# First LSTM sweep: gate o's projected inputs copied out by ScalarE, the rest by VectorE, with two stores for a pair of steps

**Trace summary.** One profiled execution on the slowest core, in us unless ns is written; L12 is line 12 of the kernel. 1 busy time (PEld: TensorE's weight loads), 2 busy tenths in 40 slices (PEclk: granted clock), 3 DMA queues, 4 the chain that ended last, 5 costly groups with the idle time before them and its releaser, 6 DMA issues.

```text
span 2402.6 us, 46078 instructions
## 1 busy us (share of the span) xinstructions
PE 2094.8 (87%) x14220; PEld 1687.2 (70%) x14220; DVE 1617.1 (67%) x4262; ACT 1177.4 (49%) x3155; POOL 160.3 (7%) x185
## 2 busy tenths in 40 slices
PE   4678989999999999999899899988888888888734
PEld 3457876666666666666687788878877887888623
DVE  6756888777777777777277677755565565655684
ACT  2354435555555555555232566655554554555615
POOL 3233001000000000000000000000000000000060
PEclk9789998999999999999999999999999999999975
DMA  4222220010010110100332122233333332334103
GB/s 111 72 75 70 95 96 26 26 31 24 29 31 24 31 31 22 31 28 26 110 97 65 52 119 103 119 103 118 112 94 102 113 117 85 111 111 119 60 7 100
DMA packets 100568, 173.79 MB, mean 72 GB/s; under 512 B 7901, under 2 KB 74779, under 8 KB 100221
## 3 DMA queue, kind: packets, MB, share of 16 engines
q1 hardware_dynamic: 70538, 86.80, 11.3%
q10 hardware_dynamic: 28240, 81.21, 10.9%
q0 software_dynamic: 1744, 5.21, 0.7%
HBM read 114.63 MB, written 58.56 MB: 72 GB/s over the span
## 4 chain that ended last, share of the span: by engine, by line
PE 51%; DVE 18%; ACT 9%; issue 8%; ACTq 2%; DMA 2%; DVEq 1%; POOL 0%; SPq 0%; POOLq 0%
PE psum L626 25%; PE psum L779 8%; PE psum L621 7%; PE psum L736 4%; DVE scr L1579 3%; DVE scr L1577 3%; ACT scr L1047 2%; ACT scr L1055 2%; DVE scr L1575 2%; DMA out_dram<-wq 2%; DVE scr L1371 2%; DVE bufB L1497 1%; DVE bufB L1581 1%; ACTq L1066 1%; ACT scr L1014 1%
## 5 line engine op out<-in xcount | busy, mean ns | idle before, releaser
L626 PE MATMUL psum<-halves,counts 128*128 128x512 f32 x2401 | 759.8, 423 | 16.2 <-ACT counts L952 16.2
L1396 DVE TENSOR_TENSOR wx<-rs_buf 128x392 bf16<-128x392 bf16 (+1 forms) x1568 | 545.0, 390 | 212.2 <-PE psum L621 208.4
L779 PE MATMUL psum<-bufB,wx 128*128 x4800 | 602.0, 282 | 81.8 <-DVE bufB L1581 72.8
L779 PEld LDWEIGHTS psum<-bufB,wx 128*128 128x128 f32 x4800 | 563.7, 193 | 120.0 <-issue 109.1
L952 ACT ACTIVATE counts<-psum 128x392 fp32r<-128x392 f32 x784 | 390.3, 498 | 359.1 <-PE psum L621 357.7
L626 PEld LDWEIGHTS psum<-halves,counts 128*128 128x128 f32 x2401 | 393.7, 189 | 65.9 <-ACT counts L952 21.8
L621 PEld LDWEIGHTS psum<-wx 128*128 128x128 bf16 x3136 | 170.8, 99 | 199.0 <-issue 192.0
L621 PE MATMUL psum<-wx 128*128 128x98 bf16 x3136 | 284.8, 213 | 4.0 <-DVE wx L1396 2.9
L1581 DVE TENSOR_TENSOR bufB<-scr 128x125 f32 (+1 forms) x300 | 87.1, 290 | 146.6 <-ACT scr L1055 146.6
L736 PE MATMUL psum<-bufA,wx 128*128 (+1 forms) x800 | 180.1, 376 | 3.1 <-POOL rs_buf L487 3.1
L1055 ACT ACTIVATE scr<-scr 128x125 f32<-128x125 f32 x300 | 92.2, 307 | 172.1 <-DVE scr L1579 172.1
(11 more groups left out here) (249 smaller groups left out, 2232.9 us busy)
## 6 DMA issues: line engine op xcount, KB each, us to landing
bufA<-gates_of_x ACTq DMA_DIRECT2D x144, 500.0 KB, 3.4
gates_of_x<-bufB SPq DMA_DIRECT2D x24, 1000.0 KB, 3.9
x_times_eps_plus_sums<-scr SPq DMA_DIRECT2D x50, 128.0 KB, 1.7
sums_by_feature<-scr SPq DMA_DIRECT2D x50, 128.0 KB, 1.9
scr<-x_times_eps_plus_sums SPq DMA_DIRECT2D x49, 128.0 KB, 2.0
wx<-in_x_dram SPq DMA_DIRECT2D x25, 250.0 KB
x_plus_mix<-wx SPq DMA_DIRECT2D x25, 250.0 KB, 4.7
bufB<-x_plus_mix SPq DMA_DIRECT2D x25, 250.0 KB, 2.7
```

Source lines behind the costliest of these rows:

```text
L626: return mm(psum[:, 3 + v, :], cnt[v][:, hi, :], xhl[:, hi, :, :].rearrange("p s d -> p (s d)"), start=(hi == 0), stop=(hi == NT - 1))
L779: return mm(gate_half(u, m, gate), whhv[:, k, (2 * gate + m) * P:(2 * gate + m + 1) * P], h, start=False, stop=(k == 1), skip_group_check= ...
L1396: last = tt(to, tab2[:, 0:k_, :].unsqueeze(1).broadcast_to([P, PER // 2, k_, 2]), keysT[v][:, part_, g0:g0 + PER // 2, :].unsqueeze(2).bro ...
```

**Old kernel.**

| What | Value |
|---|---|
| Time, median of 3 runs | 2405.26 us (2391.13 to 2406.4) |
| Profiled execution: its time / its span | 2404.46 us / 2402.6 us |
| First sweep's loop, 1345 to 1565 us: PE, DVE, ACT busy, of 220.00 us | 213.21, 157.09, 137.66 us |
| Granted TensorE clock there, as a share of full speed | 1.00 |
| Copy out of a projected half gate on DVE (L1497), 192 of them | 474 ns |
| ACT, one activation of 128x250 read from psum, in the later sweeps (L1047) | 367 ns |
| ACT table loads of 1283 ns in the loop's window | 11 |
| Store of a pair's projected inputs, 1000 KB: issue to landing | 3.9 us |

**Task.**

```python
x_proj = jnp.einsum('btd,gd->btg', x, W_ih) + b_ih + b_hh
def step(carry, xp):
    h, c = carry
    gates = xp + h @ W_hh.T
    i, f, g, o = jnp.split(gates, 4, axis=-1)
    c = jax.nn.sigmoid(f) * c + jax.nn.sigmoid(i) * jnp.tanh(g)
    h = jax.nn.sigmoid(o) * jnp.tanh(c)
    return ((h, c), h)
```

**Modification.** ScalarE copies out the two halves of gate o at the end of each pair, behind the tanh of the cell of its second step, as an Identity with the bias. VectorE copies the other six. The store of a pair is cut in two: gates i, f and g (3/4 of the columns) wait for VectorE, gate o for ScalarE. TensorE waits for ScalarE's count before gate o. The first pair's copies stay on VectorE. The rest of the diff (a semaphore `zero_v` in the place of two) touches other stages and only shares one counter there.

```diff
                 for v in (1, 0):
-                    sp.wait_ge(S["kept_v"], 16 * i + (24 - 8 * v))
-                    sp.dma_start(pre_d[ds(4 * i + (4 - 2 * v), 2), :, :].rearrange("t p n -> p t n"),
-                                 pre_out[v].rearrange("p s g c j -> p s (g c j)")).then_inc(S[f"pre_st{v}"], 16)
+                    sp.wait_ge(S["kept_v"], 12 * i + (18 - 6 * v))
+                    sp.dma_start(pre_d[ds(4 * i + (4 - 2 * v), 2), :, 0:3 * HC].rearrange("t p n -> p t n"),
+                                 pre_out[v][:, :, 0:3, :, :].rearrange("p s g c j -> p s (g c j)")).then_inc(S[f"pre_st{v}"], 16)
+                    sp.wait_ge(S["kept_a"], 4 * i + (6 - 2 * v))
+                    sp.dma_start(pre_d[ds(4 * i + (4 - 2 * v), 2), :, 3 * HC:4 * HC].rearrange("t p n -> p t n"),
+                                 pre_out[v][:, :, 3:4, :, :].rearrange("p s g c j -> p s (g c j)")).then_inc(S[f"pre_st{v}"], 16)
...
                 for n_, (g, done) in enumerate(zip(GATE_ORDER, ("i_mm", "g_mm", "f_mm", "o_mm"))):
-                    pe.wait_ge(S["kept_v"], 8 * p + (2 * n_ + 2))
+                    pe.wait_ge(S["kept_v"], 6 * p + min(2 * n_ + 2, 6))
+                    if g == 3:
+                        pe.wait_ge(S["kept_a"], 2 * p + 2)
                     recur(v, s, g, S[done])
...
                 for v in range(2):
                     for s in range(2):
                         time_step(act.snap(4 * i + (2 * v + s + 1)), v, s)
+                    act.wait_ge(S[f"pre_st{1 - v}"], 32 * i + 1)
+                    act.wait_ge(S["pre_mm"], 8 * i + (4 * v + 8))
+                    for c in range(2):
+                        fn(pre_out[1 - v][:, :, 3, 1 - c, :], psum[:, 4 * (1 - v) + 3, c * HC:(c + 1) * HC].rearrange("p (s j) -> p s j", s=2),
+                           ACT.Identity, bias=bias_c[:, 6 + c:7 + c]).then_inc(S["kept_a"], 1)
...
                 leave(2 * p + 2, 1)
-                for m in (3, 6, 7):
-                    keep(p + 1, w, m)
+                keep(p + 1, w, 3)
```

More of the change, by code:

```diff
@@ L233, in build @@
             "xt_ps", "xt_A", "k_ps", "k_min", "k_exp", "k_v", "m_mm", "ks_ps", "m_z",
-            "rz_v", "ctx_sb", "ctx_z", "ctx_ps", "ctx_v", "mg_ps", "mg_sb",
+            "ctx_sb", "zero_v", "ctx_ps", "ctx_v", "mg_ps", "mg_sb",
             "q_ps", "q_neg", "q_act", "q_v", "nd_ps", "nd_v", "pj_ps", "pj_act", "mix_st0", "mix_st1", "x2_ld0", "x2_ld1",
@@ L240, in build @@
             "st_v", "g_mm", "i_mm", "f_mm", "o_mm", "si_act", "tg_act", "sf_act", "so_act", "prod_v", "c_v", "th_act", "h_v",
-            "sw_d", "sw_v", "cnt_mm", "cnt_z", "flag_v", "w_low", "pre_mm", "kept_v", "pre_st0", "pre_st1", "pre_ld0", "pre_ld1",
+            "sw_d", "sw_v", "cnt_mm", "cnt_z", "flag_v", "w_low", "pre_mm", "kept_v", "kept_a", "pre_st0", "pre_st1", "pre_ld0", "pre_ld1",
             "hif_mm", "hg_mm", "ho_mm", "hif_act", "htg_act", "hso_act", "hc_v", "hth_act", "hh_v", "fill_a", "fill_d",
@@ L1037, in _ @@
             for v in range(2):
-                act.wait_ge(S[f"pre_st{v}"], 1 + 16 * (LS // 4))
-            act.wait_ge(S["kept_v"], 8 * (LS // 2))
+                act.wait_ge(S[f"pre_st{v}"], 1 + 32 * (LS // 4))
+            act.wait_ge(S["kept_v"], 6 * (LS // 2))
             def fill(u, gates):
@@ L1352, in _ @@
             dve.tensor_copy(ksum, psum[:, 7, 0:D]).then_inc(S["ctx_sb"], 1)
-            dve.memset(ctxb[:, :, :], 0.0).then_inc(S["ctx_z"], 1)
-            dve.memset(ksb[:, :, :], 0.0).then_inc(S["ctx_z"], 1)
-            dve.wait_ge(S["ctx_z"], 2)
+            dve.memset(ctxb[:, :, :], 0.0).then_inc(S["zero_v"], 1)
+            dve.memset(ksb[:, :, :], 0.0).then_inc(S["zero_v"], 1)
+            dve.wait_ge(S["zero_v"], 2)
             dve.wait_ge(S["ctx_ps"], 1)
@@ L1421, in _ @@
                         dve.wait_ge(S["ht_sb"], k * TURNS + 1)
-                        dve.memset(row_b[1], 0.0).then_inc(S["rz_v"], 1)
-                        dve.wait_ge(S["rz_v"], k + 1)
+                        dve.memset(row_b[1], 0.0).then_inc(S["zero_v"], 1)
+                        dve.wait_ge(S["zero_v"], k + 3)
                     hot(dve.snap(k * STEP_UNITS + u), 0, 0, u)
@@ L1507, in keep_first @@
                               bias_c[:, m:m + 1], None, ALU.add)
-                last.then_inc(S["kept_v"], 1)
+                last.then_inc(S["kept_v" if m < 6 else "kept_a"], 1)
             def enter(now, s):
@@ L1550, in _ @@
                 for v in range(2):
-                    pair(2 * i + v, v, 16 * i + 1)
+                    pair(2 * i + v, v, 32 * i + 1)
             for s in range(2):
@@ L1564, in _ @@
             for v in range(2):
-                dve.wait_ge(S[f"pre_st{v}"], 1 + 16 * (LS // 4))
+                dve.wait_ge(S[f"pre_st{v}"], 1 + 32 * (LS // 4))
             def fill(u, gates):
```

**Forecast.** The prediction took TensorE, nearly always busy in the first sweep's loop, as the bound. From 2405.3 us it took 3.6 for earlier copies and added 10 for the delayed table load: about 2412 us, range 2402 to 2420.

**After the run.** New time over old: 1.0057, so slower.

The kernel takes 2415.42 us (median of 8 runs, 2413.9 to 2416.82); the kernel before, on the same chip, 2402.13 us. The ratio is 1.0057, 95% interval 1.0042 to 1.0072: slower by 10 to 17 us, which is within 1%. The ratios in this document are estimates with an interval of their own and differ a little from the quotients of the medians beside them.

A forecast was written before the change was run, and what follows sets the result against it.

The forecast's parts named there:

- What bounds the loop: First sweep's loop: TensorE nearly always busy, a pair 9.15 us, one regular wait of 0.28 us before gate o.
- The copies gain 0.15 us a pair, 3.6 us in all: Before gate o: ScalarE's copies end near 1454.55 instead of 1454.72, so TensorE regains about 0.15 us, 24 times.
- The load stacks up behind the copies: +0.9 us, 11 times, 10 us: Head of each loop turn: the 1.28 us table load queues behind the copies, delaying gates 1.6 us against 0.85 of slack.
- The sum: Whole kernel: 2405.3 - 3.6 + 10 = about 2412 us, no change by a bound of 1%.
- Identity might ask for a table of its own: Each pair: two 1.28 us loads beside the copies, about 1.7 us beyond slack, 2446 us; chance given only as little.
- Two stores and a lighter VectorE change nothing on the path: First sweep's path: splitting the store and relieving VectorE were claimed to change nothing; no term in the sum.

**Why the prediction was right, and where its terms were off.**

The main cause: ScalarE's two copies of gate o, about 0.8 us, and the table load of 1.28 us at the head of each loop turn stand one behind the other ahead of the gates' activations. The state h, which TensorE needs for its next recurrent products, hangs on these activations; it has some slack, as TensorE is busy with the next pair's projection meanwhile. In the loop only copies and load together exceed this slack. The first sweep took 229.95 us with the load alone (the kernel before), 229.60 with the copies alone, 229.74 with neither, and 241.74 with both (the changed kernel). With a sigmoid ahead of the loop, which moves the load out of it, the changed kernel took 2401.9 us against 2401.3 of the kernel before; with the load in the loop, 2415.4 against 2402.1. Two activations with unused results at the place of the copies made the kernel before as slow (2416.9 us) with nothing else changed.

- **What bounds the loop.** The prediction had TensorE busy all the time but for a wait of 0.28 us a pair. That held: the first sweep's pair is 9.15 us, and moved only where TensorE waited more or less.
- **The copies gain 0.15 us a pair, 3.6 us in all.** This step failed in its size. The pair without the load became only 0.04 us shorter; over 24 pairs that is 1.0 us. The copies were taken at 0.37 us each, from a read of psum in the later sweeps that has no bias, and to begin at 1453.7, that is 0.05 us after the recurrent products. (Two of 0.37 from 1453.7 end at 1454.44; the prediction wrote 1454.55 and gave no reason for the 0.11 between.) In the trace of the changed kernel they begin 0.20 us after the recurrent products and take 0.47 us each with about 0.10 us of overlap, so they end 1.03 us after them, where VectorE's had ended 1.06 us after them. The wait of gate o went from 0.28 to 0.24 us. The right duration stood in the trace of the kernel before: an Identity with a bias, read from psum at this very shape, in an earlier stage, 466 ns on average and with no table load of its own (line; shape and count; busy us, mean ns; idle before it):

```profile
L934 ACT ACTIVATE wx<-psum,cols 128x250 f32<-128x250 f32 x50 | 20.7, 466 | 60.0 <-PE psum L599 60.0
```

  The Trainium skill, "ScalarE: Activation LUTs", section "What ACT_TABLE_LOAD costs", gives an activation whose bias is a per-partition operand 280 ns + 0.833 ns a column, an estimate of 0.49 us for 250 columns, and an overlap of about 93 ns between neighbours. The trace agrees within 5%, with 466 ns for one and 0.83 us for two.
- **The load stacks up behind the copies: +0.9 us, 11 times, 10 us.** The mechanism and the count were right, the size was low. The pair with the load grew by 1.06 us, after the 0.04 that the copies gain there too, so TensorE's new wait for h cost 1.10 us and not 0.9, and 12.1 us in all. The prediction had a delay of 1.6 us, less 0.85 of slack, and 0.15 for the earlier copies. The delay measured 1.68: the gates began 2.34 us after the recurrent products instead of 0.66. The slack was about 0.63: h ended at 1457.76 and TensorE took it at 1458.45, less the 0.06 us that pass between the two where TensorE waits for h. The prediction read the slack up to 1458.61, the end of the projection's row, and such rows reach 0.16 us past the start of what follows them. And the gain of the copies was 0.04 and not 0.15. That comes to 1.68 - 0.63 + 0.04 = 1.09 us.
- **The last pair** was not in the sum. It has no projection behind it, so ScalarE's copies, which come ahead of its gates too, are not hidden: it took 10.71 us instead of 10.12, and 0.46 of the 0.59 us is a longer wait for h.
- **The sum.** The terms were -3.6 + 10 = +6.4 us; measured were -1.0 + 12.1 + 0.6 = +11.7 us, against +11.8 in the first sweep of the two traces and 10 to 17 us by the ratio. All three terms that were off pull the same way, so the loss was nearly twice the one forecast. That the time, 2415.4 us, lay only 3.4 above the forecast of 2412 is in part luck: the sum started from 2405.3 us for the kernel before, the median of three runs, and over eight runs that kernel took 2402.1.
- **Identity might ask for a table of its own.** It did not: 11 loads in the window before and after. So the 1.7 us a pair that this was priced at were not put to the test. By the Trainium skill, "ScalarE: Activation LUTs", section "Table sets: the hidden batching unit", cheap functions such as identity and copy are in every set. The trace agrees.
- **Two stores and a lighter VectorE change nothing on the path.** Both held. The kernel before with two stores took 2402.55 us, a ratio of 1.0003 (0.9994 to 1.0013). VectorE's busy time in the whole kernel fell from 1617.1 to 1595.4 us, and with the load out of the loop the changed kernel was not faster than the kernel before beyond the noise (ratio 0.9999, 0.999 to 1.0009).

**What to carry to other kernels.**

Before work is moved to an engine because it has idle time, see what stands at the place where the work goes: two delays that are each hidden can come out together, and their price is what exceeds the slack, not their length. In a loop, look for a table load at its head; when the functions of the body share one table, one activation ahead of the loop takes the load out of every turn, which here was worth nothing in the kernel before and about 12 us in the changed one (first sweep 241.74 to 229.60 us). A copy that still waits for the same matmul frees its reader only by as much as it ends earlier, here 0.04 us. And before a duration is taken for an operation in a new place, look for a row with the same function, source, shape and bias: the one without a bias took 367 ns, the one with it 466.

**What the runs showed of the hardware that was not expected.**

- The table load cost ScalarE 1.30 us in all: in the changed kernel the copies ended at 1458.91 and the gates began at 1460.22, with the 1.28 us record between them. The Trainium skill, "ScalarE: Activation LUTs", section "What ACT_TABLE_LOAD costs", adds a drain of about 1.38 us to a load of 1.283 us for each switch to another set. The load agrees, but of the drain no trace here shows anything on the path. In an earlier stage of the kernel before a load stands between a Sqrt and an Exp; around it one activation ended at 51.32 us and the next began at 52.63, 1.31 later. The measured time decides.
- An activation of 128x250 with a bias took 500 ns when it read SBUF and 465 ns when it read psum. Both stand side by side, 48 of each, in the changed kernel with the load moved out of the loop and two more activations put behind the two copies of each pair.
